# Residual, rectifier and batch statistics of finished nodes moved into the turns of the segment sum of a relational graph layer

## The edit

The nodes are cut into 45 chunks: 40 of 262 nodes from node 1572 on, four head chunks below 1572, and one last chunk of 448 nodes. In turns 25 to 64 DVE finishes one chunk per turn: one operation takes the larger of h and zero and adds the residual, and the next takes the statistics. h begins as the bias, copied, instead of as zeros. In the last turn the direct transform is issued ahead of the sums of its last group, and DVE finishes the head chunks ahead of the group after the turns. ACT's pass over h and GpSimd's additions are gone. A set of small DVE operations in stage one tests that the targets are ordered as this needs; if they aren't, the kernel takes the other branch, which gathers all tiles from the table. The statistics lie in another tile, and the residual's matmul and its evacuation stand after the second quarter of a turn instead of at its end.

```diff
 BN_STEPS = 10
-CHUNKS = [(c, min(BANK, N_NODES - c)) for c in range(0, N_NODES, BANK)]
+CHUNK = 262
+CHUNK_TURN = 25
+CHUNK_TURNS = TURNS - CHUNK_TURN
+CHUNK_FROM = 6 * CHUNK
+CHUNK_END = CHUNK_FROM + CHUNK_TURNS * CHUNK
+HEAD = [(0, 394), (394, 394), (788, 392), (1180, 392)]
+CHUNKS = ([(CHUNK_FROM + c * CHUNK, CHUNK) for c in range(CHUNK_TURNS)] + HEAD
+          + [(CHUNK_END, N_NODES - CHUNK_END)])
+LAST_DIRECT = (TURNS - 1) * DIRECT_PER_TURN
...
-            pool.wait_ge(h_done, 1)
-
-            pool.wait_ge(res_free, RES_CHUNKS + 1)
-            for c, (c0, m) in enumerate(CHUNKS):
-                if c % 3 != 0:
-                    pool.wait_ge(relu_ready, c + 1)
-                    nc.gpsimd.tensor_tensor(xT[0:F, c0:c0 + m], hT[:, c0:c0 + m], xT[0:F, c0:c0 + m],
-                                            ALU.add).then_inc(y_ready_pool, 1)
...
+                        if q == 1 and not (isinstance(i, int) and i == 0):
+                            res_chunk(i)
+
+                def last_turn(i):
+                    for q in range(QUADS):
+                        n = QUADS * i + q
+                        if q == QUADS - 1:
+                            transform(i, 0)
+                            transform(i, 1)
+                        sum_group(q, i, narrow(q), WINDOW, n + 1, n + 1)
+                        if q < 2:
+                            transform(i - 1, q)
+                        if q < QUADS - 1:
+                            sum_pair(n, i, q)
+                        if q == QUADS - 2:
+                            sum_pair(n + 1, i, q + 1)
+                        if q == 1:
+                            res_chunk(i)
+                    for n in range(TURNS * QUADS, GROUPS - FIRST_GROUP):
+                        sum_group(n % QUADS, n // QUADS, narrow(n % QUADS), WINDOW, n + 1, n + 1,
+                                  **tail(FIRST_GROUP + n))
...
-                with pe.Fori(1, TURNS) as i:
+                with pe.Fori(1, TURNS - 1) as i:
                     both(i)
-                    res_chunk(i)
-                for n in range(TURNS * QUADS, GROUPS - FIRST_GROUP):
-                    sum_group(n % QUADS, n // QUADS, narrow(n % QUADS), WINDOW, n + 1, n + 1, **tail(FIRST_GROUP + n))
-                transform(TURNS - 1, 0)
-                transform(TURNS - 1, 1)
+                last_turn(TURNS - 1)
...
-            act.wait_ge(h_done, 1)
-            for c, (c0, m) in enumerate(CHUNKS):
-                nc.scalar.activation(hT[:, c0:c0 + m], hT[:, c0:c0 + m], ACT.Relu,
-                                     bias=cols[:, 0:1]).then_inc(relu_ready, 1)
...
-            dve.wait_ge(keys_made, 5)
+            first_base, next_base = base_row[0:1, FIRST_GROUP:GROUPS - 1], base_row[0:1, FIRST_GROUP + 1:GROUPS]
+            a, b, c, d = (0, ORDERED, ORDERED + CHUNK_TURNS, ORDERED + CHUNK_TURNS + DIRECT_TILES)
+            nc.vector.tensor_tensor(order[:, a:b], first_base, next_base, ALU.subtract).then_inc(keys_made, 1)
+            at = FIRST_GROUP + QUADS * CHUNK_TURN
+            nc.vector.scalar_tensor_tensor(
+                out=order[:, b:c], in0=node_iota[0:1, CHUNK_FROM // CHUNK + 1:CHUNK_FROM // CHUNK + 1 + CHUNK_TURNS],
+                scalar=float(CHUNK), in1=base_row[0:1, at:at + QUADS * (CHUNK_TURNS - 1) + 1:QUADS],
+                op0=ALU.mult, op1=ALU.subtract).then_inc(keys_made, 1)
+            nc.vector.scalar_tensor_tensor(
+                out=order[:, c:d], in0=direct_base_row[0:1, :], scalar=float(1 - CHUNK_FROM),
+                in1=direct_span_row[:, :], op0=ALU.add, op1=ALU.add).then_inc(keys_made, 1)
+            nc.vector.tensor_scalar(order[:, d:d + DIRECT_PER_TURN], direct_base_row[0:1, LAST_DIRECT:DIRECT_TILES],
+                                    -1.0, float(HEAD[-1][0]), ALU.mult, ALU.add).then_inc(keys_made, 1)
+            dve.wait_ge(keys_made, 9)
+            nc.vector.tensor_reduce(order_max[:, :], order, AX.X, ALU.max).then_inc(keys_made, 1)
+            dve.wait_ge(keys_made, 10)
+            nc.vector.scalar_tensor_tensor(out=span_max[:, 1:2], in0=order_max[:, :], scalar=float(NARROW),
+                                           in1=span_max[:, 1:2], op0=ALU.mult, op1=ALU.max).then_inc(keys_made, 1)
...
+            def start_h(first, end):
+                nc.vector.tensor_copy(hT[:, first:end], cols[:, 0:1].broadcast_to([F, end - first])
+                                      ).then_inc(h_zeroed, 1)
...
-                nc.vector.memset(hT[:, z * ZERO_COLUMNS:(z + 1) * ZERO_COLUMNS], 0.0).then_inc(h_zeroed, 1)
+                start_h(z * ZERO_COLUMNS, (z + 1) * ZERO_COLUMNS)
...
+            def add_residual(c, at, m):
+                nc.vector.scalar_tensor_tensor(out=xT[0:F, bass.ds(at, m)], in0=hT[:, bass.ds(at, m)], scalar=0.0,
+                                               in1=xT[0:F, bass.ds(at, m)], op0=ALU.max, op1=ALU.add
+                                               ).then_inc(y_ready, 1)
+
+            def chunk_stats(c, at, m):
+                dve.wait_ge(y_ready, c + 1)
+                nc.vector.bn_stats(stats[:, bass.ds(c * 6, 6)], xT[0:F, bass.ds(at, m)]).then_inc(stats_ready, 1)
...
+                        chunk = i - CHUNK_TURN
+                        if finish and q == 0:
+
+                            dve.wait_ge(sum_free, n + QUADS)
+                            dve.wait_ge(res_free, i)
+                            add_residual(chunk, CHUNK_FROM + chunk * CHUNK, CHUNK)
+                        if finish and q == 1:
+                            chunk_stats(chunk, CHUNK_FROM + chunk * CHUNK, CHUNK)
...
+                def last_turn(i):
+                    chunk = i - CHUNK_TURN
+                    for q in range(QUADS):
+                        n = QUADS * i + q
+                        g = FIRST_GROUP + n
+                        if q == 0:
+                            dve.wait_ge(sum_free, n + QUADS)
+                            dve.wait_ge(res_free, i)
+                            add_residual(chunk, CHUNK_FROM + chunk * CHUNK, CHUNK)
+                            starts = load_bases(base_row, g, QUADS)
+                        if q == 1:
+                            chunk_stats(chunk, CHUNK_FROM + chunk * CHUNK, CHUNK)
+                            direct_bases = load_bases(direct_base_row, (i - 1) * DIRECT_PER_TURN, DIRECT_PER_TURN)
+                        if q == 2:
+                            dve.wait_ge(sum_free, n + QUADS)
+                            for j in range(DIRECT_PER_TURN):
+                                add_direct(i - 1, j, direct_bases[j])
+                        for p in ((0,), (1,), (2, 3), ())[q]:
+                            for j in range(PAIR):
+                                select_pair(QUADS * i + p, p, j)
+                        selection(g + 1, (q + 1) % 2)
+
+                        dve.wait_ge(window_summed, n + 1)
+                        add_window(n, q, starts[q])
+
                 both(0)
-                with dve.Fori(1, TURNS) as i:
+                with dve.Fori(1, CHUNK_TURN) as i:
                     both(i)
-                narrow_tail(FIRST_GROUP, TURNS)
-                last_bases = load_bases(direct_base_row, (TURNS - 1) * DIRECT_PER_TURN, DIRECT_PER_TURN)
-                dve.wait_ge(sum_free, GROUPS - FIRST_GROUP + QUADS)
+                with dve.Fori(CHUNK_TURN, TURNS - 1) as i:
+                    both(i, finish=True)
+                last_turn(TURNS - 1)
+
+                last_bases = load_bases(direct_base_row, LAST_DIRECT, DIRECT_PER_TURN)
+                dve.wait_ge(sum_free, TURNS * QUADS + QUADS)
                 for j in range(DIRECT_PER_TURN):
                     add_direct(TURNS - 1, j, last_bases[j])
+                dve.wait_ge(res_free, RES_CHUNKS + 1)
+                for c in range(CHUNK_TURNS, len(CHUNKS) - 1):
+                    add_residual(c, *CHUNKS[c])
+                    if c > CHUNK_TURNS:
+                        chunk_stats(c - 1, *CHUNKS[c - 1])
+                chunk_stats(len(CHUNKS) - 2, *CHUNKS[-2])
+                narrow_tail(FIRST_GROUP, TURNS)
+                add_residual(len(CHUNKS) - 1, *CHUNKS[-1])
+                chunk_stats(len(CHUNKS) - 1, *CHUNKS[-1])
...
-            for c, (c0, m) in enumerate(CHUNKS):
-                if c == 0:
-
-                    dve.wait_ge(res_free, RES_CHUNKS + 1)
-                    add_y(0)
-                if c % 3 == 1 and c + 2 < len(CHUNKS):
-                    add_y(c + 2)
-                if c % 3 == 0:
-                    dve.wait_ge(y_ready_dve, c // 3 + 1)
-                else:
-                    dve.wait_ge(y_ready_pool, c - c // 3)
-                nc.vector.bn_stats(stats[:, c, :], xT[0:F, c0:c0 + m]).then_inc(stats_ready, 1)
```

More of the change, by code:

```diff
@@ L94 @@
 BN_STEPS = 10
-CHUNKS = [(c, min(BANK, N_NODES - c)) for c in range(0, N_NODES, BANK)]
+CHUNK = 262
[7 more added lines that the diff above has]
+LAST_DIRECT = (TURNS - 1) * DIRECT_PER_TURN
```

(51 more changed lines are left out.)

## The program it belongs to

```python
dst = minimum((12500 * uniform(key, (200000,)) ** 2.0).astype(int32), 99999)   # then sorted, src with it
W = einsum('rb,bio->rio', comp, basis)
msg = x[src] * weight
s = segment_sum(msg, etype * N + dst, R * N).reshape(R, N, -1)
h = relu(einsum('rni,rio->no', s, W) + bias)
y = h + relu(x @ res_w.T + res_b)
mean, var = jnp.mean(y, axis=0), jnp.var(y, axis=0)
g = (y - mean) * rsqrt(var + 1e-5) * gamma + beta
out = layernorm(x + g, axis=-1)
```

## Where the time went without the edit

| | |
|---|---|
| median of 3 runs | 2061.82 us |
| profiled execution's own time | 2059.87 us |
| its span | 2058.0 us |
| mean granted TensorE clock | 0.876 of full |
| TensorE busy | 1582.6 us (77%) |
| GpSimd (POOL) busy | 1534.8 us (75%) |
| VectorE (DVE) busy | 1107.8 us (54%) |
| ScalarE (ACT) busy | 420.7 us (20%) |
| DMA rate, first third / middle / last | about 395 / 39 / up to 63 GB/s |

### Its profile

How to read it: one execution, slowest core, us unless ns; L and a number is a source line. 1 busy time by engine, 2 the same in 40 slices (tenths; PEclk the granted TensorE clock), 3 DMA queues, 4 the chain that set the end, 5 groups by cost and what they waited for, 6 DMA issues and landing times.

```text
span 2058.0 us, 39101 instructions
## 1 busy us (share of the span) xinstructions
PE 1582.6 (77%) x11264; PEld 1026.9 (50%) x11264; DVE 1107.8 (54%) x3162; ACT 420.7 (20%) x585; POOL 1534.8 (75%) x1597
## 2 busy tenths in 40 slices
PE   4898999999993777777677767878777778787854
PEld 2333433333331555655565556656555566565644
DVE  5756766656663554454545555444445454544447
ACT  4333333333331111111111111111111111111133
POOL 7777777777777777777777777777777777777763
PEclk8999999999997899899987998787899977878777
DMA  9999999999997122111211212121211111111101
GB/s 338 347 407 395 400 397 398 403 397 399 393 392 266 40 39 40 37 40 39 40 38 40 39 39 40 37 40 37 40 39 39 39 40 37 40 38 39 38 18 63
DMA packets 163355, 308.07 MB, mean 150 GB/s; under 512 B 38533, under 2 KB 85580, under 8 KB 162990
## 3 DMA queue, kind: packets, MB, share of 16 engines
q1 hardware_dynamic: 111969, 255.67, 32.0%
q0 software_dynamic: 50016, 51.30, 12.8%
q10 hardware_dynamic: 1338, 0.79, 0.1%
HBM read 81.84 MB, written 225.77 MB: 149 GB/s over the span
## 4 chain that ended last, share of the span: by engine, by line
POOL 52%; issue 24%; SPq 8%; DMA 6%; PE 5%; DVE 4%; ACT 0%; DVEq 0%; POOLq 0%; ACTq 0%
POOL gathered_rows L436 43%; POOL h_arena L394 10%; SPq L322 6%; DMA message_table<-y_stage 4%; SPq L327 2%; PE psum L603 1%; PE psum L537 1%; PE psum L485 1%; DMA row_index<-src_cols 1%; PE psum L486 1%; PE psum L487 1%; DVE y_stage L1042 1%; DMA gathered_rows<-message_table,row_index 1%; DVE y_stage L818 1%; PE psum L500 0%
## 5 line engine op out<-in xcount | busy, mean ns | idle before, releaser
L436 POOL DMA_INDIRECT gathered_rows<-message_table,row_index x1043 | 1004.4, 963 | 317.8 <-issue 315.4
L500 PE MATMUL psum<-y_stage,gathered_rows 128*64 128x128 f32 x2086 | 423.2, 314 | 355.1 <-DMA gathered_rows<-message_table,row_index 317.8
L394 POOL DMA_INDIRECT h_arena<-x_rows,direct_src x520 | 498.9, 959 | 158.8 <-issue 153.3
L500 PEld LDWEIGHTS psum<-y_stage,gathered_rows 128*64 128x64 f32 x2086 | 250.9, 151 | 541.4 <-DMA gathered_rows<-message_table,row_index 447.3
L690 ACT COPY y_stage<-psum 128x512 f32<-128x512 f32 x260 | 152.4, 586 | 1162.5 <-PE psum L537 609.3
L886 DVE TENSOR_TENSOR h_arena<-h_arena,psum 64x128 f32 x261 | 73.1, 280 | 540.0 <-PE psum L500 537.5
L523 PE MATMUL psum<-y_stage 128*64 128x256 f32 x2080 | 359.6, 437 | 0.0
L485 PE MATMUL psum<-w_lowhigh,x_hl 128*128 128x512 bf16 x784 | 300.4, 383 | 66.3 <-DVE x_hl L800 32.0
L818 DVE COPY y_stage<-psum 128x1024 f32<-128x1024 f32 x196 | 239.5, 1225 | 190.7 <-DMA message_table<-y_stage 122.6
L537 PE MATMUL psum<-y_stage,w_pairs 128*64 128x64 f32 x4160 | 330.8, 252 | 0.0
L537 PEld LDWEIGHTS psum<-y_stage,w_pairs 128*64 128x64 f32 x4160 | 329.2, 167 | 0.3 <-issue 0.3
(11 more groups left out here) (83 smaller groups left out, 425.9 us busy)
## 6 DMA issues: line engine op xcount, KB each, us to landing
message_table<-y_stage SPq DMA_DIRECT2D x392, 512.0 KB, 7.9
gathered_rows<-message_table,row_index POOLq DMA_INDIRECT x1043, 2.4
x_direct<-h_arena SPq DMA_DIRECT2D x104, 160.0 KB, 7.4
y_stage<-x_direct SPq DMA_DIRECT2D x260, 64.0 KB, 1.9
h_arena<-x_rows,direct_src POOLq DMA_INDIRECT x520
xT<-x2T SPq DMA_DIRECT2D x1, 6144.0 KB, 30.7
out<-y_stage SPq DMA_DIRECT2D x12, 256.0 KB, 2.0
h_arena<-basis SPq DMA_DIRECT2D x1, 2048.0 KB, 8.9
```

What stands on the lines that cost most here:

```text
L394: pool.indirect_dma_start(out=direct_rows[:, s, k, :], out_offset=None, in_=x_rows, in_offset=bass.IndirectOffsetOnAxis(ap=direct_src[:, t ...
L436: pool.indirect_dma_start(out=gathered_rows[0:rows, slot, :], out_offset=None, in_=table, in_offset=bass.IndirectOffsetOnAxis(ap=row_index ...
L500: last = nc.tensor.matmul(psum[0:F, q * BANK:q * BANK + width], gathered_rows[0:rows, slot, :], rhs(k, rows), start=(k == 0), stop=(k == t ...
```

## On the chip

The kernel needs nearly the same time, 0.41% more.

The changed kernel takes 2068.01 us (median of 12 runs, 2063.3 to 2070.81) where the kernel before takes 2058.47 us beside it (median of 12): the ratio is 1.0041, 95% interval [1.0029, 1.0053]. It is slower by about 9.5 us. The profiled execution has a span of 2067.6 us (before: 2058.0) at a mean granted clock of 0.877 (before: 0.876).

What follows compares the result with a forecast made beforehand. GpSimd's 1043 table gathers were taken to set the time, with DVE's added work hidden. The tail would save 24 us, less 0 to 4 us for h's copies, order test and new code: 2040 us, range 2033 to 2051.

Steps and rivals of the forecast that it cites:

- what DVE does there is hidden as long as it keeps up: Table gathers: about 0.85 us more DVE work in each of 40 turns of 20.5 us is covered by four buffer groups.
- The rival: Turns with chunks: DVE's two-SBUF-operand addition slows GpSimd's gathers, 0.75 us a turn, 30 us over 40 turns, 2068 us; slower 0.03.
- The tail: After the last gather: work leaves the tail, so it ends near 1998 us instead of 2022, 24 us saved.
- The exit from the branch: Tail, between DVE's last addition and the aggregate: leaving the branch costs some 2.5 us.
- the larger aggregate: End of the tail: the aggregate over the statistics takes 1.4 us instead of 0.8.
- What the start of h, the order test and new code give back: Starting h by copies instead of memsets, the order test and new code paths give back 0 to 4 us.

## Looking back

### Why the prediction was wrong

The prediction was 2040 us (2033 to 2051), faster with a chance of 0.93; the kernel became 9.5 us slower (2058.5 to 2068.0).

**The main cause.** In turns 25 to 64 DVE's new operations lengthen GpSimd's gathers, and the gathers set the time there. In the profiled executions these 40 turns took 836.1 us instead of 814.4, all of it in the length of the gathers. A turn has 16 of them: the seventh ones grew by 22.7 us in sum, the fourth and fifth by 6.0, and the last three shrank by 8.4. The chunk's statistics, 0.42 us, stood between a window addition and six selection operations, and made a stretch of 2.6 us in which DVE never pauses. The seventh gather, which falls into it, went from 1.08 to 1.65 us on average. With the statistics left out of the turns the ratio to the kernel before fell from 1.0041 to 0.9953, about 18 us. With the statistics kept but moved behind the selections, where DVE then waits for TensorE, it fell to 0.9948, about 19 us: 2051.9 us beside 2062.9 for the kernel before, so the same work in another order makes the change a gain of 11 us.

**The step that failed** was the first: "what DVE does there is hidden as long as it keeps up". It put the price of 40 turns with 0.85 us more DVE work each at nothing; they cost 21.7 us. DVE did keep up, busy 50% of the stretch of the table gathers in both kernels (the prediction's 54% is the share of the whole execution), and GpSimd's idle time between these gathers stayed the same, 317.8 and 317.9 us. But a busy share and four groups of buffers only tell whether one engine waits for another's results. The gathers are slowed inside, and they have no slack. The kernel before had the sign of it: the minimum of its gathers was 0.903 us, the median 0.944, and some took up to 1.464.

**The rival was named and given too little.** The prediction's strongest way to slower was that DVE's added work lands on the gathers; it priced 40 turns at 30 us (at 0.75 us a turn, where its own figure for the work was 0.85) and came to 2068 us. That this is the time measured is in part luck: the trace shows 21.7 us in these turns, and 12.5 more in stage one and turns 0 to 24, which this rival didn't hold. It blamed the residual's operation, which reads two operands from SBUF. That was the wrong one: with neither operation in the turns the kernel took 2043.7 us (2057.8 for the kernel before beside both), with the residual's alone 2046.4, so it costs about 2.7 us, little more than the scatter of these runs. What it had in hand was one pair of durations, 1.11 us beside GpSimd's additions against 0.68 alone, and a chance of 0.03 was small for a mechanism that rows already hinted at, in the stage where GpSimd sets the time.

**The tail was right.** The prediction forecast that the aggregate comes 24 us earlier; from the last gather to the aggregate the traces show 38.8 us before and 13.4 after, 25.5 saved. The exit from the branch (2.3 us of issue, forecast 2.5) and the larger aggregate (1.36 us, forecast 1.4) came as put.

**What the start of h, the order test and new code give back was put too small.** The prediction allowed 0 to 4 us for all of it. The copies alone, in place of memsets, cost 4.3 us: the gathers of raw rows beside them took 1.5 to 2.2 us, and with the memset back the stretch from the first raw gather to the first table gather fell from 661.6 to 657.4 us.

**Turns 0 to 24** took 8.2 us more in the profile after, before any chunk is finished, and no term of the prediction holds that. Over them TensorE's mean granted clock was 0.79 instead of 0.87. Both rows are of 100 us well inside these turns (after the time, busy us and instruction counts of PE, PEld, DVE, ACT and POOL, then granted clock, DMA share, GB/s), first the kernel before:

```profile
970.00:1070.00 100.00, 73.74 (x650) 57.98 (x649) 50.50 (x180) 13.40 (x25) 75.93 (x80) 0.89 0.20 39
```

and the changed kernel:

```profile
970.00:1070.00 100.00, 79.16 (x638) 63.10 (x635) 47.99 (x174) 12.43 (x24) 76.23 (x79) 0.74 0.18 38
```

The gathers of these 25 turns were above 0.944 us by 4.6 us in sum before, by 12.7 after. Six kernels that differ from the changed one only in turns 25 to 64 or in stage one took 506.9 to 511.0 us for these turns, against 504.0. The 506.9 is of the one whose clock there was as before (0.88); the other five and the changed kernel, at 0.79 to 0.83, took 509.5 to 512.3. So, on one profile of each, some 3 us of the 8.2 come without a lower clock, and the rest goes with it. Whether the change brings the lower clock isn't settled: with one profile of the kernel before, chance can't be told from cause. In these turns the change also moves the residual's matmul and its evacuation from the end of a turn to behind its second quarter; no run puts that back, so it stays an untested suspect. That something is lost outside the two operations shows in the times too: with both left out of the turns, the kernel was 14.1 us faster than the kernel before. Its trace has the tail 24.2 us shorter and stage one 4.3 longer, which alone would leave about 20.

**What is shown and what isn't.** Shown is that an added operation ahead of the selections holds the gather back by about half a microsecond more at the same phase (0.70 to 0.91 us above 0.944 instead of 0.21 to 0.27), be it the statistics on either side of the window addition or a maximum reduction behind it. Shown is also that the same statistics behind the selections don't, and that the float32 copies of the bias hold a gather back and memsets don't. Which resource is held was not measured, nor why 0.42 us more of DVE work costs 0.5 us more of gather; whether the length of DVE's stretch counts or the number of operations in it is open too. The Trainium skill, in SBUF — State Buffer, section "SBUF: two separate sides", says that DVE and GpSimd share one pair of SBUF ports by an exclusive lock, and that a float32 copy from SBUF to SBUF keeps GpSimd from writing the descriptors of its DMAs. The trace agrees for the bias copy: the gather issued 0.06 us behind its start took 1.98 us, and ended 0.82 us after the copy's end. In the kernel before, the seventh gathers end by the same 0.82 us after the first selection's end in 42 turns. The statistics alone showed no lock: none of the 40 gathers beside them, once they stood behind the selections, was held past what the last selection explains.

### What to carry to other kernels

Where GpSimd issues the indirect gathers that set the time, DVE isn't free however idle it looks: look at the spread of the gathers' own lengths against what DVE does in that moment, not only at who waits for whom. Put added DVE work where DVE is about to wait anyway, and don't lengthen its unbroken stretches, above all not ahead of the operations that already hold gathers up. A gain at the end of a kernel has to be weighed against the whole time over which the moved work now runs: here 25.5 us were won in the tail, and 21.7 us given back over 40 turns by half a microsecond each, with 12.5 more in the stages ahead of them.

### What the runs showed of the hardware that wasn't expected

- A DVE copy of 64x2048 float32 (1.22 us) lengthened a gather from 0.94 to 1.98 us; a memset of the same tile (1.76 us) lengthened none. Four gathers behind such copies ended 0.81 or 0.82 us after the copy's end.
- A gather beside DVE's selections is let through at fixed points. In the kernel before, with the window addition alone ahead of them, a seventh gather that began 0.12 to 0.42 us behind the first selection's start ended 1.34 to 1.36 us after that start (0.82 us after the first selection's end) in 42 turns, and lost up to 0.29 us; one that began within 0.10 us of it ended at 1.11 to 1.14, and one that began later than 0.42 lost at most 0.01. It goes both ways: in the same 42 turns DVE's third selection took 0.49 us instead of 0.33 and ended 0.05 us after the gather. With 0.42 us more DVE work ahead, 26 of 40 ended at 1.89 or 2.01.
- In the kernel before, the gathers' lengths went with TensorE's clock, though TensorE isn't what bounds these turns. Stretches of five turns with a mean granted clock of 0.88 to 0.92 had gathers above 0.944 us by 0.06 to 0.22 us a turn; those at 0.75 to 0.80 had 0.44 to 0.67 us a turn, most of it at the last three gathers of a turn, which run while DVE makes the direct additions and the selections between them. It isn't a rule: a stretch at 0.79 among turns 25 to 64 of the changed kernel had 0.01 us a turn at those three.
